# A decoder layer on eight cores: weights loaded at once, fewer unused matmuls, a maximum in pieces and a shorter router chain

### What is the reference?

```python
# x: (4, 256, 256) f32; ctx: (4, 256, 256); bias zero
x = x + attn(_layernorm(x), wq, wk, wv, wo)   # 16 heads of 128, 4 key heads, rope, window of 128 + 128
x = x + xattn(_layernorm(x), ctx, bias)       # both operands rounded to fp8 e4m3 by one global maximum each
x = x + ffn(_layernorm(x), router, gate, up, down)   # 32 experts of 96, top 4 by softmax, shares renormalised
# xattn: scale = 448 / max(|x|); q = clip(x * scale, -448, 448) to e4m3; bmm; rescaled
# ffn: every expert is computed for all tokens and weighted by the token's share (zero for most)
```

### What was edited?

The staging buffer goes: each weight piece is loaded into the place of its own low part, and the low part is then made in place; the transfers of all pieces are issued without waits, in a new order. One unused matmul of two goes behind the first transposes, the one behind the first key goes, and two of four behind the second key. ACT splits wq1, and DVE lowers it, ahead of the first query instead of behind it. The context's maximum is taken in four pieces in turns 3, 4, 4 and 5, and a small reduction joins them. The context's scaling goes to ACT, and DVE clamps both ends in one operation. From step 12 on the second half of the values has a PSUM bank of its own. The epsilon of the second and third normalisation is added on POOL; the router reads its logits from PSUM, without the copies of the logits and of the chosen indices. The cross product stands between the two halves of the projected context, and each chunk's gate is issued one chunk earlier.

```diff
-WARM_START, WARM_NORMED, WARM_KEY = 3, 2, 1
-BRIDGE_KEY, BRIDGE_QUERY, BRIDGE_TURN, BRIDGE_PROBS, BRIDGE_ROWS, BRIDGE_SCORES = 1, 4, 4, 2, 2, 0
+WARM_START, WARM_NORMED, WARM_KEY = 3, 1, 0
+BRIDGE_KEY, BRIDGE_QUERY, BRIDGE_TURN, BRIDGE_PROBS, BRIDGE_ROWS, BRIDGE_SCORES = 1, 2, 4, 2, 2, 0
+OWN_BANK_FROM = 12
...
         proj_hi = sb(ctx, "proj_hi", [P, len(PROJ), 1024], F32R)
+        plain = ExitStack()
+        proj_raw = sb(plain, "proj_raw", [P, len(PROJ), 1024], F32)
+        plain.close()
         proj_lo = sb(ctx, "proj_lo", [P, len(PROJ), 1024], F32R)
...
+        own_o_ps = proj_ps[:, 1, :]
...
+        def w_raw(name):
+            return out_raw[:, OUTS.index(name), :] if name[1] == "o" else proj_raw[:, PROJ.index(name), :]
+        def o_bank(s, blk):
+            return own_o_ps if blk and s >= OWN_BANK_FROM else o_ps[:]
...
 # SP, load_piece
-                    if split_no[name] >= STAGES:
-                        sp.wait_ge(weight_lo, split_no[name] - STAGES + 1)
-                    sp.dma_start(stage[:, split_no[name] % STAGES, :], src).then_inc(piece_loaded[n], 16)
+                    sp.dma_start(w_raw(name), src).then_inc(piece_loaded[piece_no[name]], 16)
 # SP, the order of the transfers behind the tables
-                for b in range(1, B):
-                    load_x(b)
-                for name in split_order[2:4]:
+                load_piece("wq1")
+                load_piece("wv")
+                load_x(1)
+                for name in split_order[4:7]:
                     load_piece(name)
                 sp.dma_start(ctx_raw[:], ctx_in).then_inc(ctx_loaded, 16)
+                for b in range(2, B):
+                    load_x(b)
+                for name in split_order[7:]:
+                    load_piece(name)
...
-                for name in split_order[4:]:
-                    load_piece(name)
-                sp.wait_ge(weight_lo, len(PIECES))
 # PE, values
-                    wait(pe, o_lo_done, 2 * s + blk)
+                    wait(pe, o_lo_done, 2 * s + (blk if s <= OWN_BANK_FROM else blk - 1))
+                    if (s, blk) == (OWN_BANK_FROM, 1):
+                        pe.wait_ge(proj_free, len(unit_no))
 # PE, projected context and cross product
-                for cc in range(CC):
+                def columns(cc):
                     for n in range(CC):
                         last = nc.tensor.matmul(x3_ps[:, cc, :], ctx_c[:, n, cc * P:(cc + 1) * P], xqt[:, n, :],
                                                 start=False, stop=n == CC - 1, skip_group_check=True)
-                last.then_inc(x3_full, 1)
+                    return last
+                columns(0)
...
                 last.then_inc(cross_full, 1)
+                columns(1).then_inc(x3_full, 1)
...
 # PE, experts
-                        if c:
-                            hidden(c, GATE, gate_ps, silu_done, gate_full)
                         hidden(c, UP, up_ps, h_ready, up_full)
+                    if c + 1 < CHUNKS:
+                        hidden(c + 1, GATE, gate_ps, silu_done, gate_full)
 # ACT
+                def ctx_multiply():
+                    raw = ctx_raw[:, OWN, :]
+                    act.wait_ge(ctx_scale, 1)
+                    nc.scalar.activation(raw, raw, ACT.Identity, scale=q_scale[:, 1:2]).then_inc(ctx_multiplied, 1)
...
                 key(0)
+                split_piece("wq1")
                 query(0, 0)
-                split_piece("wq1")
 # DVE
                 key(0)
-                query(0, 0)
                 rotate_key(0)
                 lower_piece("wq1")
+                query(0, 0)
...
-                def ctx_largest():
+                def ctx_largest(b):
                     dve.wait_ge(ctx_loaded, 16)
-                    link(dve, dve_chain, dve_links, nc.vector.tensor_reduce(
-                        amax_row[:], ctx_raw[:], AX.XY, ALU.max, apply_absolute_value=True))
-                    nc.vector.tensor_copy(ctx_amax_wide[:], amax_row[:].to_broadcast([P, P])).then_inc(ctx_amax, 1)
+                    last = nc.vector.tensor_reduce(amax_rows[:, b:b + 1], ctx_raw[:, b, :], AX.X, ALU.max,
+                                                   apply_absolute_value=True)
+                    if b == B - 1:
+                        link(dve, dve_chain, dve_links, last)
+                        nc.vector.tensor_reduce(amax_row[:], amax_rows[:], AX.X, ALU.max).then_inc(ctx_amax, 1)
...
+                    dve.wait_ge(ctx_multiplied, 1)
                     link(dve, dve_chain, dve_links, nc.vector.tensor_scalar(
-                        raw, raw, q_scale[:, 1:2], FP8_MAX, ALU.mult, ALU.min))
-                    link(dve, dve_chain, dve_links, nc.vector.tensor_scalar(
-                        raw, raw, -FP8_MAX, None, ALU.max))
+                        raw, raw, FP8_MAX, -FP8_MAX, ALU.min, ALU.max))
...
-                chain(nc.vector.tensor_copy(logits_sb[:], logits_ps))
-                chain(nc.vector.max(top8[:], logits_sb[:]))
-                nc.vector.tensor_scalar(below_top[:], logits_sb[:], top8[:, 0:1], None,
+                chain(nc.vector.max(top8[:], logits_ps))
+                nc.vector.tensor_scalar(below_top[:], logits_ps, top8[:, 0:1], None,
                                         ALU.subtract).then_inc(router_top, 1)
-                chain(nc.vector.max_index(top_at[:], top8[:], logits_sb[:]))
-                chain(nc.vector.tensor_copy(top_no[:], top_at[:, 0:TOP_K]))
+                chain(nc.vector.max_index(top_at[:], top8[:], logits_ps))
...
 # POOL, ahead of the two powers to -1/2 (on DVE the same additions go)
+                    chain(nc.gpsimd.tensor_scalar(var_two[:, ts], mean_var_two[:, ts, 1], LN_EPS, None, ALU.add))
...
+                    chain(nc.gpsimd.tensor_scalar(mean_var_own[:, which, 1:2], mean_var_own[:, which, 1:2], LN_EPS, None,
+                                                  ALU.add))
```

More of the change, by code:

```diff
@@ L32 @@
 CHUNK_W = 2 * PART + CB * C
-STAGES = 2
 EARLY_CHUNKS = 2
@@ L166, in bass_decoder_layer @@
         expert_no = sb(top, "expert_no", [P, TOP_K, E], F32)
-        ctx_amax_wide = sb(top, "ctx_amax_wide", [P, P], F32)
+        amax_rows = sb(top, "amax_rows", [P, B], F32)
         stats_own = sb(top, "stats_own", [P, 2, 6], F32)
@@ L182, in bass_decoder_layer @@
         ctx = ExitStack()
-        stage = sb(ctx, "stage", [P, STAGES, 1024], F32)
+        sb(ctx, "up_to_ctx", [P, 2, 1024], F32)
         ctx_raw = sb(ctx, "ctx_raw", [P, B, CC * C], F32)
@@ L206, in bass_decoder_layer @@
         out_hi = sb(ctx, "out_hi", [P, len(OUTS), 1024], F32R)
+        plain = ExitStack()
+        out_raw = sb(plain, "out_raw", [P, len(OUTS), 1024], F32)
+        plain.close()
         out_lo = sb(ctx, "out_lo", [P, len(OUTS), 1024], F32R)
@@ L257, in bass_decoder_layer @@
         x3t_lo = sb(ctx, "x3t_lo", [P, CC, P], F32R)
-        logits_sb = sb(ctx, "logits_sb", [P, E], F32)
         top8 = sb(ctx, "top8", [P, 8], F32)
         top_at = sb(ctx, "top_at", [P, 8], U32)
-        top_no = sb(ctx, "top_no", [P, TOP_K], F32)
         below_top = sb(ctx, "below_top", [P, E], F32)
@@ L342, in bass_decoder_layer @@
         ctx_scale = sem("ctx_scale")
+        ctx_multiplied = sem("ctx_multiplied")
         ctx_magic = sem("ctx_magic")
@@ L445, in load_piece @@
                 def load_piece(name):
-                    n = piece_no[name]
-                    if split_no[name] >= STAGES:
-                        sp.wait_ge(weight_lo, split_no[name] - STAGES + 1)
                     src = {"q": wq_in, "k": wk_in, "v": wv_in, "o": wo_in}[name[1]]
                     src = src.rearrange("p g n -> g p n")[int(name[2]) if len(name) > 2 else 0]
-                    sp.dma_start(stage[:, split_no[name] % STAGES, :], src).then_inc(piece_loaded[n], 16)
+                    sp.dma_start(w_raw(name), src).then_inc(piece_loaded[piece_no[name]], 16)
                 def load_x(b):
@@ L582, in values @@
                     for n, (c, t) in enumerate(pairs):
-                        last = mm3(o_ps[:], (v_hi[:, b % 2, t, ds], v_lo[:, b % 2, t, ds]),
+                        last = mm3(o_bank(s, blk), (v_hi[:, b % 2, t, ds], v_lo[:, b % 2, t, ds]),
                                    (pt_hi[:, c, :], pt_lo[:, c, :]), n == 0, n == len(pairs) - 1)
@@ L642, in ctx_spread @@
                     pe.wait_ge(ctx_amax, 1)
-                    nc.tensor.transpose(proj_ps[:, u % 2, 0:P], ctx_amax_wide[:], ident[:]).then_inc(proj_full, 1)
+                    nc.tensor.transpose(proj_ps[:, u % 2, 0:P], amax_row[:].to_broadcast([P, P]), ident[:]).then_inc(proj_full, 1)
                 def bridge(times):
@@ L842, in split_piece @@
                     act.wait_ge(piece_loaded[piece_no[name]], 16)
-                    nc.scalar.activation(w_flat(name, 0), stage[:, split_no[name] % STAGES, :],
+                    nc.scalar.activation(w_flat(name, 0), w_raw(name),
                                          ACT.Copy).then_inc(weight_hi, 1)
@@ L938, in o_half @@
```

(47 more changed lines are left out.)

### What does the profiler show before the change?

The page is one execution under the profiler, slowest core; times in us unless marked ns, Lnnn a source line. Parts: engine busy times, 40 slices in busy tenths (PEclk is TensorE's granted clock), DMA queues, the critical chain, the costliest instruction groups (busy, mean ns, idle before and its releaser), DMA issues.

```text
span 281.3 us, 5730 instructions; the slowest of 8 cores (279.5 to 281.3 us)
## 1 busy us (share of the span) xinstructions
PE 260.2 (92%) x1847; PEld 237.7 (84%) x1847; DVE 242.4 (86%) x660; ACT 219.2 (78%) x566; POOL 192.8 (69%) x161
## 2 busy tenths in 40 slices
PE   5587789899999989999989999999999999999996
PEld 2376578798999979999989998999999988778995
DVE  0749979999999899889998898979998789768983
ACT  1377689999998979697789897989888979447631
POOL 0038669956699968759776578668486859719980
DMA  6887312000020000000000003600049100491000
GB/s 115 288 217 223 87 66 75 2 0 3 1 78 0 0 2 1 2 1 0 2 1 2 0 3 97 242 0 2 0 140 325 43 2 0 131 317 58 1 3 19
DMA packets 4637, 17.96 MB, mean 64 GB/s; under 512 B 768, under 2 KB 1664, under 8 KB 3456
## 3 DMA queue, kind: packets, MB, share of 16 engines
q1 hardware_dynamic: 4608, 17.60, 20.3%
HBM read 17.47 MB, written 0.13 MB: 63 GB/s over the span
## 4 chain that ended last, share of the span: by engine, by line
PE 64%; DVE 20%; ACT 8%; issue 5%; DMA 2%; POOL 0%; DVEq 0%; ACTq 0%; POOLq 0%
PE proj_ps L501 17%; PE acc_ps L501 12%; PE o_ps L501 9%; PE score_ps L501 6%; PE pt_ps L567 5%; PE score_ps L554 3%; ACT probs L919 3%; DVE q_rot L1156 2%; DMA x_res<-x_in 2%; PE gate_ps L501 2%; PE up_ps L501 2%; PE acc L797 2%; DVE q_rot L1139 2%; ACT swap L863 2%; DVE pt_lo L1113 2%
## 5 line engine op out<-in xcount | busy, mean ns | idle before, releaser
L919 ACT ACTIVATE probs<-probs,row_max 128x128 f32<-128x128 f32 (+1 forms) x128 | 57.2, 450 | 7.2 <-DVE row_max L1175 6.4
L1625 POOL TENSOR_TENSOR probs<-probs,row_inv 128x512 f32<-128x512 f32 (+1 forms) x32 | 49.1, 1534 | 9.0 <-DVE row_inv L1198 9.0
L1598 POOL TENSOR_TENSOR swap<-swap,sin_sb 128x512 f32<-128x512 f32 x32 | 45.4, 1417 | 8.0 <-ACT swap L864 7.8
L501 PE MATMUL proj_ps<-xnt_hi,proj_hi 128*128 128x256 f32 x160 | 47.7, 298 | 3.1 <-DVE q_rot L1139 1.1
L501 PE MATMUL proj_ps<-xnt_hi,proj_lo 128*128 128x256 f32 x160 | 45.2, 283 | 0.0
L501 PE MATMUL proj_ps<-xnt_lo,proj_hi 128*128 128x256 f32 x160 | 45.2, 283 | 0.0
L1156 DVE TENSOR_TENSOR q_rot<-q_rot,swap 128x512 f32<-128x512 f32 x32 | 38.1, 1190 | 0.1
L501 PEld LDWEIGHTS proj_ps<-xnt_hi,proj_hi 128*128 128x128 f32 x160 | 30.7, 192 | 5.3 <-DVE q_rot L1139 1.9
L501 PE MATMUL acc_ps<-out_hi,o_hi 128*128 128x256 f32 x120 | 33.8, 282 | 0.0
L501 PE MATMUL acc_ps<-out_lo,o_hi 128*128 128x256 f32 x120 | 33.5, 279 | 0.0
L501 PE MATMUL acc_ps<-out_hi,o_lo 128*128 128x256 f32 x120 | 33.5, 279 | 0.0
(11 more groups left out here) (279 smaller groups left out, 825.0 us busy)
## 6 DMA issues: line engine op xcount, KB each, us to landing
raw_middle<-expert_in SPq DMA_DIRECT2D x3, 1152.0 KB, 11.5
raw_end<-expert_in SPq DMA_DIRECT2D x3, 1152.0 KB, 13.0
raw_early<-expert_in SPq DMA_DIRECT2D x2, 1152.0 KB, 9.3
stage<-wq_in SPq DMA_DIRECT2D x4, 512.0 KB, 5.6
stage<-wo_in SPq DMA_DIRECT2D x4, 512.0 KB, 4.3
x_res<-x_in SPq DMA_DIRECT2D x4, 256.0 KB, 7.1
ctx_raw<-ctx_in SPq DMA_DIRECT2D x1, 1024.0 KB, 8.6
stage<-wk_in SPq DMA_DIRECT2D x1, 512.0 KB, 8.4
```

The lines of the kernel that those rows point to most:

```text
L501: last = nc.tensor.matmul(dst, a, b_, start=start and n == 0, stop=stop and n == 2, skip_group_check=skip)
L919: last = nc.scalar.activation(p, p, ACT.Exp, bias=row_max[:, s % 2, h, blk:blk + 1], scale=-1.0, accum_out=row_sum[:, s % 2, h, blk:blk + 1])
L1598: nc.gpsimd.tensor_tensor(v, v, sin_sb[:].unsqueeze(1).to_broadcast([P, 2, T]), ALU.mult).then_inc(rope_sin, 1)
L1625: nc.gpsimd.tensor_tensor(p, p, inv, ALU.mult).then_inc(prob_norm, 1)
```

### How fast was the old version?

| | before |
|---|---|
| time, median of 3 runs | 283.04 us (282.28 to 283.56) |
| the profiled execution: its time, and the span of its slowest core | 283.11 us, 281.3 us |
| busy share of the span: PE, DVE, ACT, POOL | 92%, 86%, 78%, 69% |
| chain that ended last, by engine | PE 64%, DVE 20%, ACT 8%, issue 5%, DMA 2% |
| DMA | 17.96 MB, mean 64 GB/s |

### What happened to the run time?

The edit saved 1.4% of the run time.

The changed kernel took 279.33 us, the median of 5 runs (278.50 to 279.54), against 283.00 us of the kernel before (282.28 to 283.56, 5 runs): the recorded ratio is 0.9862, 95% interval 0.9839 to 0.9885 (the two medians alone give 0.9870). Its profiled execution took 279.38 us, with a span of 277.3 us on the slowest core.

A forecast was written before the change was run, and what follows sets the result against it. From about 64 us PE was taken to bound the kernel, with the vector and activation engines pacing the start and a few stretches. Terms 2.0 + 0.9 + 1.0 + 1.3 = 5.2 us gave 277.8 us, range 275.6 to 280.6.

The forecast's parts named there:

- the maximum in four pieces: Middle of attention: one piece cost PE 1.23 us of idle time; four pieces were to give 0.9 us back.
- The scaling moved to ACT: Middle of attention: the context's scaling moved to ScalarE, counted as nothing.
- The start: Ahead of the first queries: fewer unused passes and wq1's earlier lowering, counted at 2.0 us together.
- the first query's projection: Start: with fewer passes ahead, the first query waits for its own weights' low part and starts some 1.2 us earlier.
- The strongest way to a slower kernel: Start: fewer passes leave the matrix clock lower, losing about 4 us, time about 285 us; chance of slower 0.08.
- The part of the forecast that put wq1's lowering into an idle stretch of DVE: Start: wq1's lowering fills DVE's 2.08 us idle ahead of the first query's cosine product; within the 2.0 us.
- The end of attention: End of attention: PE idled 1.12 us for the values' low part; a second bank takes 1.0 us of it.
- The epsilon on POOL: Router and experts: moving the epsilon to GpSimd, counted as neutral.
- Router and experts: Last stretch: both copies go, and the third chunk's earlier gate fills 0.98 us of idle PE; 1.3 us in all.

### Why the direction and the range held, and the terms of the sum did not

The forecast was 277.8 us (275.6 to 280.6), 5.2 us less than before; 279.33 were measured, 3.7 less. The direction held and the time lies in the range, but the largest term of the sum was mis-sized, a loss and a gain were not counted, and it is luck that some of these misses cancelled.

**The main cause of the gain** is that DVE was relieved in the middle of attention. From the first low part of the values to the own rows' transposes the kernel took 156.33 us instead of 158.17, on the median core, 1.84 of the 3.7 us. There the chain of waits ran through DVE's one reduction of the context over 2048 elements (2.27 us), with a copy behind it (0.80 us), and later through DVE's two scaling operations; PE waited 1.2 us for DVE behind the first and 0.9 behind the second, and in the changed kernel it waits at neither place. Of the shares in the 1.84 us only that of the four pieces is shown by a run of its own. The forecast was 0.9 us for the maximum in four pieces, and its turns gave 1.06, of which 0.47 hang on the pieces: with the maximum in one piece again the stretch took 156.80 us (the time, 0.9879 of before against 0.9862, is not clear of the noise). The other 0.58 appear although the reduction is in one piece, at the place where the copy went, which the forecast did not name.

**The scaling moved to ACT was counted as nothing, and about 0.8 us appear in its turn.** Two DVE operations (0.47 and 0.86 us) became one of 0.41, with ACT doing the multiplication. The step that failed is the zero itself: in the kernel before, both operations stood on the chain and PE was busy 8.13 of 9 us there, and it is busy 8.93 of 9 now (stretch and its length in us, then PE, PEld, DVE, ACT, POOL, PEclk, DMA share, GB/s; before and after):

```profile
138.00:147.00 9.00, 8.13 (x67) 7.76 (x66) 8.90 (x26) 6.74 (x19) 7.63 (x8) 1.00 0.00 1
```

```profile
136.00:145.00 9.00, 8.93 (x74) 8.57 (x73) 8.93 (x26) 7.60 (x21) 8.41 (x9) 1.00 0.00 1
```

This share is read from where the gain appears, not from a run of its own.

**The start was counted at 2.0 us, the largest term, and gave about 0.8.** Counted from the first statistics, which wait for the first input, to the first low part of the values, the mean of the eight cores fell from 27.03 to 26.27 us (25.95 to 26.42 in four other kernels with the same start), the median by 1.3. That the slowest core reached the first low values 0.63 us earlier is luck: its first statistics began at 5.23 us instead of 7.61, and from there it took 28.37 us instead of 26.63. The forecast let the first query's projection start 1.2 us earlier and run as fast as before. It starts earlier on the median core, 6.5 us behind the first statistics instead of 7.7, but each half of that step failed on some cores. On three of the eight it starts only after 7.7 to 8.2 us, because PE waits 1.2 to 1.7 us for the low part of the projection's weights (no core waited before), whose transfer landed at 10.7 to 10.9 us there; whether the transfers now issued behind that piece delay it is not shown. And with fewer passes ahead of it the engine is at the lower clock on part of the cores: on the slowest core the granted clock was 0.50 (1.2 GHz) from 10 to 19 us, and its matmuls came 0.213 us apart instead of 0.119, as on four other cores. The Trainium skill, in "TensorE: Matmul & The Clock Gate", Part 1, says that a throttled clock is the engine's default state and that activity releases it. The runs agree: with the passes put back that projection ran at 0.118 to 0.120 us per matmul on all eight cores. The strongest way to a slower kernel that the forecast named, fewer passes leaving the engine at the lower clock, was thus real in part, with a smaller price. But putting the passes back won no time (0.9860 of before, and a mean of 26.41 us for the stretch), because the passes themselves stand on the chain. Passes and clock are an even trade here, as far as these runs can tell. Holding back the transfers that share the engines with wq1, the piece of the query weights that is lowered next, moved its split from 14.1 to 13.2 us and gave no time clear of the noise (0.9855), so the landing of wq1 does not appear as the limit. The part of the forecast that put wq1's lowering into an idle stretch of DVE held: from the first query's cosine product to the first low values it takes 15.45 us on the median core instead of 16.20.

**The end of attention was counted at 1.0 us; PE gained 1.66, and 1.10 of it were lost at the row maximum.** The wait for the low part of the values (1.1 us in two waits) is gone, and with the second bank for the values taken out again, and nothing else, the stretch was 1.60 us longer, so the bank is the cause. But the time from the last output projection to the spread of the row maximum grew from 3.00 to 4.10 us, because POOL was not faster by as much: it makes the remainders of the expert chunks, and the last root stands behind them. That is the term that was missing. In the kernel before, DVE's operations and POOL's root ended here within 0.1 us of each other and PE waited 0.2 us, so that the rows showed hardly a wait, and the forecast counted none. With one of POOL's remainders moved behind the row maximum the 4.10 us became 2.69, which shows the cause; but the experts then took 0.80 us more, since POOL's work was only moved. Of the bank's gain 0.86 us get past the row maximum, close to the forecast of 1.0 by luck, since two errors of opposite sign met.

**The epsilon on POOL was counted as neutral and costs about 0.2 us**: with that of the second normalisation back on DVE, the 4.10 us became 3.77, but attention up to there took 0.17 us more (the kernel ran at 0.9831 of the time before, 0.9797 to 0.9865, which is not clear of 0.9862).

**Router and experts were counted at 1.3 us and gave 1.01.** From the row maximum's transpose to the last operation 34.80 us became 33.79. The copies are gone, the cross product comes earlier, and PE runs from the logits into the first experts without a gap; what each of the three gave was not run alone.

POOL's remainders also hold up DVE, which the timeline of both kernels shows at the row maximum. Before:

```profile
240.88 1.84 POOL L437 TENSOR_TENSOR low_middle<-raw_middle,high_rotated 128x768 fp32r<-128x768 f32 x1
...
242.83 0.69 POOL L1646 TENSOR_TENSOR rstd_two<-var_two,minus_half 128x2 f32<-128x2 f32 x1
...
243.11 0.17 DVE L1479 TENSOR_TENSOR above_mean<-row_most,mean_var_two 128x8 f32<-128x8 f32 x1
...
243.39 0.17 DVE L1481 TENSOR_TENSOR above_mean<-above_mean,below_mean 128x8 f32<-128x8 f32 x1
```

After:

```profile
237.66 1.85 POOL L447 TENSOR_TENSOR low_middle<-raw_middle,high_rotated 128x768 fp32r<-128x768 f32 x1
...
238.31 1.23 DVE L1503 TENSOR_TENSOR above_mean<-row_most,mean_var_two 128x8 f32<-128x8 f32 x1
...
240.64 0.17 DVE L1507 CUSTOM_DVE_ANT_0 above_mean<-above_mean,rstd_two 128x8 f32<-128x8 f32 x1 [0.82 <-POOL rstd_two L1667]
```

The same subtraction on 128x8 elements took 0.17 us when POOL was free and 1.23 us when it was issued while a remainder ran; it ended at 239.54, and the remainder at 239.51. The Trainium skill, in "SBUF — State Buffer", section "SBUF: two separate sides", says that DVE, for an operation with two inputs in SBUF, and GpSimd share a pair of ports that one holds for a whole instruction while the other waits. This trace agrees, with 1.23 us against 0.17. The delay cost nothing of its own here: DVE then still waited 0.82 us for POOL's root.

### What carries over to other kernels?

Before a gain of the matrix engine is counted to the end, look at which engine meets it at the next join: an engine that ends there at the same moment is a limit, though the rows show hardly a wait for it. On a vector engine that paces the others, count every wait of the matrix engine for it, and look in the chain for the long operation that stands ahead of the releaser: here the waits named `q_rot` and `row_max`, and the chain the reduction and the scaling. Unused matmuls that keep the clock up are to be priced against the work behind them, on every core; here they cost about what they saved. When cores start on inputs that land at different times, count a stretch from the landing before a change is credited with it.

### What did the runs show of the hardware?

- The rate of the same twelve matmuls at the start varied from core to core in one execution, 0.120 to 0.213 us each, with the same program; with the unused passes put back ahead of them it was 0.118 to 0.120 on all, in both kernels that did so.
- The granted clock in the records is not always that of the rows: the kernel before shows 1.00 up to 19 us on its slowest core, where four passes took 2.76 us and two later ones 0.81. So the distance between matmuls is to be read beside it.
- The first statistics, which wait for the first input of 256 KB, began between 5.2 and 7.9 us on the cores of one execution before (5.2 and 7.6 after), a spread larger than any term of this change.
- A DVE operation of 128x8 elements took seven times as long, 1.23 us against 0.17, beside a GpSimd operation of 1.85 us; a comparison on 128x128 took 1.22 us instead of 0.29 when such an operation was moved beside it.
